# A causal attention stage rewritten around an exact row maximum, on eight cores

### What does this kernel compute?

```python
q = (x @ Wqa @ Wqb).reshape(b, s, H, D)
kv = (x @ Wkva @ Wkvb).reshape(b, s, KVH, D, 2)
k, v = (kv[..., 0], kv[..., 1])
q = _rope(q)
k = _rope(k)
...
scores = jnp.einsum('bhqd,bkhd->bhqk', q, k) * scale
causal = jnp.triu(jnp.ones((s, s), dtype=bool), k=1)
scores = jnp.where(causal[None, None], -jnp.inf, scores)
w = jax.nn.softmax(scores, axis=-1)
out = jnp.einsum('bhqk,bkhd->bqhd', w, v).reshape(b, s, E)
return out @ Wout + bout
```

### What does the change do?

The scores are computed twice. A first pass has queries on the partitions, and VectorE takes the maximum of each row from PSUM. Four small matmuls against a negated identity turn the maxima of a block into a row, which is copied into a 65th row of the queries; the keys get a row of ones there, so the second pass (keys on the partitions) gives the score less its maximum. The causal mask becomes a matmul of an identity with a table of 0 and -60000 that is added onto the 128 columns of the diagonal, in both passes. Diagonal tiles span just the columns that they need (512, 384, 256 and 128), with the 384 and the 128 packed into one tile of PSUM. The values stand beside 64 columns of ones, so that the sums leave the product on 64 partitions. VectorE evicts both halves of the result at once, ScalarE inverts the sums (a logarithm and an exponential), and GpSimd multiplies. The stage is one order of work over all heads: the first pass runs 9,216 columns ahead of the second. The load of the old masks and their casts are gone; two small tables are loaded at the start of the program. Some buffers elsewhere have new places.

```diff
+        self.c_id16 = take("c_id16", 128, BF16)
+        self.c_ng16 = take("c_ng16", 128, BF16)
+        self.c_up16 = take("c_up16", 128, BF16)
+        self.c_dn16 = take("c_dn16", 128, BF16)
...
-        self.QH = [sb(f"QH{h}", S, BF16, R(4096 * h), rows=64) for h in range(16)]
-        self.KG = [sb(f"KG{g}", S, BF16, R(65536 + 4096 * g), rows=64) for g in range(4)]
-        self.aVT = [sb(f"aVT{t}", 260, BF16, R(81920 + 544 * t)) for t in range(16)]
-        self.qlat = sb("qlat", S, BF16, R(90624), rows=64)
-        self.kvlat = sb("kvlat", S, BF16, R(94720), rows=32)
+        self.QH = [sb(f"QH{h}", S, BF16, R(4096 * h), rows=65) for h in range(16)]
+        self.KG = [sb(f"KG{g}", S, BF16, R(65536 + 4096 * g), rows=65) for g in range(4)]
+        self.aVT = [sb(f"aVT{t}", 768, BF16, R(81920 + 1536 * t)) for t in range(16)]
+        self.qlat = self.SCb
+        self.kvlat = sb("kvlat", S, BF16, self.off_sc3, rows=32)
...
-        self.M0 = [sb(f"M0_{p}", 512, BF16, R(98816 + 1024 * p)) for p in range(4)]
-        self.aPT = [sb(f"aPT{i}", 512, BF16, R(102912 + 1024 * i)) for i in range(4)]
-        self.aT64 = sb("aT64", 512, BF16, R(107008), rows=64)
-        self.aBCS = sb("aBCS", 512, F32, R(108032), rows=64)
+        self.aPT = [sb(f"aPT{i}", 512, BF16, R(106496 + 1024 * i)) for i in range(4)]
+        self.aO = [sb(f"aO{i}", 512, F32, R(110592 + 2048 * i)) for i in range(2)]
+        self.aRS = [sb(f"aRS{i}", 512, F32, R(114688 + 2048 * i)) for i in range(2)]
+        self.aMX = [sb(f"aMX{i}", 8, BF16, R(118784 + 32 * i)) for i in range(4)]
...
     def aproj_pool(self, g):
         for tt in range(16):
-            g.memset(self.aVT[tt][:].rearrange("p (g c) -> p g c", c=65)[:, :, 64:65], 1.0).then_inc(self.ap_one, 1)
+            g.memset(self.aVT[tt][:], 1.0).then_inc(self.ap_one, 1)
+        for k in range(4):
+            g.wait_ge(self.ap_one, 16 + k)
+            g.memset(self.KG[k][64:65, :], 1.0).then_inc(self.ap_one, 1)
...
     def aattn_pe(self, t):
         pA, pB = self.pA, self.pB
...
+        units, groups = self.aunits(), self.agroups()
+        maxima = {u[0]: u[6] for u in units if u[7]}
+        for what, k in self.aorder(units, groups):
+            if what == "scores":
+                n, h, b, c0, c1, col, count, last = units[k]
+                s0 = 1024 * (k % 2)
+                if k >= 2:
+                    t.wait_ge(self.at_mx, units[k - 2][6])
+                for x in range(c0, c1, 512):
+                    y = min(c1, x + 512)
+                    diag = y == 128 * (b + 1)
+                    m = t.matmul(pA[:, s0 + x - c0:s0 + y - c0], self.QH[h][0:64, 128 * b:128 * (b + 1)],
+                                 self.KG[h // 4][0:64, x:y], start=True, stop=not diag)
+                    if diag:
+                        m = t.matmul(pA[:, s0 + y - c0 - 128:s0 + y - c0], self.c_id16[:], self.c_up16[:],
+                                     start=False, stop=True)
+                m.then_inc(self.at_sp, 1)
+            elif what == "row":
+                t.wait_ge(self.at_mx, maxima[k])
+                if k >= 2:
+                    t.wait_ge(self.at_ev, k - 1)
+                for b in range(4):
+                    m = t.matmul(pB[0:1, 1024 + 512 * (k % 2) + 128 * b:1152 + 512 * (k % 2) + 128 * b],
+                                 self.aMX[k % 4][:, b:b + 1], self.c_ng16[:], start=True, stop=True)
+                m.then_inc(self.at_tp, 1)
+            elif what == "st":
+                n, h, qt, first, last, entries = groups[k]
+                s0 = 512 * (k % 2)
+                if first:
+                    t.wait_ge(self.at_row, n + 1)
+                if k >= 2:
+                    t.wait_ge(self.at_exp, k - 1)
+                for kc, col, q0, nq, diag in entries:
+                    m = t.matmul(pB[:, s0 + col:s0 + col + nq], self.KG[h // 4][0:65, 128 * kc:128 * (kc + 1)],
+                                 self.QH[h][0:65, 512 * qt + q0:512 * qt + q0 + nq], start=True, stop=not diag)
+                    if diag:
+                        m = t.matmul(pB[:, s0 + col:s0 + col + 128], self.c_id16[:], self.c_dn16[:], start=False,
+                                     stop=True)
+                m.then_inc(self.at_qk, 1)
+            else:
+                n, h, qt, first, last, entries = groups[k]
+                a0 = 1024 + 512 * (n % 2)
+                v0 = 192 * (h // 4) + (64 if h % 2 == 0 else 0)
+                t.wait_ge(self.at_exp, k + 1)
+                if first and n >= 2:
+                    t.wait_ge(self.at_ev, n - 1)
+                for kc, col, q0, nq, diag in entries:
+                    m = t.matmul(pB[:, a0 + q0:a0 + q0 + nq], self.aVT[kc][:, v0:v0 + 128],
+                                 self.aPT[k % 4][:, col:col + nq], start=first, stop=last)
+                m.then_inc(self.at_pv, 1)
     def aattn_act(self, s):
...
+        groups = self.agroups()
+        def inverse(n):
+            i, h = n % 2, n // 4
+            a, b = (64, 0) if h % 2 == 0 else (0, 64)
+            s.wait_ge(self.at_ev, n + 1)
+            if n >= 2:
+                s.wait_ge(self.at_out, n - 1)
+            s.activation(self.aRS[i][b:b + 64, :], self.aO[i][a:a + 64, :], AF.Ln).then_inc(self.at_na, 1)
+            s.wait_ge(self.at_na, 2 * n + 1)
+            s.activation(self.aRS[i][b:b + 64, :], self.aRS[i][b:b + 64, :], AF.Exp, scale=-1.0).then_inc(self.at_na, 1)
+        since = 0
+        for k, (n, h, qt, first, last, entries) in enumerate(groups):
+            since = 0 if first else since + 1
+            s0 = 512 * (k % 2)
+            width = sum(e[3] for e in entries)
             s.wait_ge(self.at_qk, k + 1)
             if k >= 4:
                 s.wait_ge(self.at_pv, k - 3)
...
+            s.activation(self.aPT[k % 4][:, 0:width], self.pB[:, s0:s0 + width], AF.Exp,
                          scale=0.125).then_inc(self.at_exp, 1)
...
+            if since == 2 and n >= 1:
+                inverse(n - 1)
+        inverse(63)
     def aattn_dve(self, v):
...
+        pA, pB = self.pA, self.pB
+        units, groups = self.aunits(), self.agroups()
+        for what, k in self.aorder(units, groups):
+            if what == "scores":
+                n, h, b, c0, c1, col, count, last = units[k]
+                s0 = 1024 * (k % 2)
+                mx = self.aMX[n % 4]
+                v.wait_ge(self.at_sp, k + 1)
+                if n >= 4 and units[k - 1][0] < n:
+                    v.wait_ge(self.at_tp, n - 3)
+                v.tensor_reduce(mx[:, col:col + 1], pA[:, s0:s0 + c1 - c0], axis=AX.X,
+                                op=ALU.max).then_inc(self.at_mx, 1)
+                if last and n % 4 >= 2:
+                    v.wait_ge(self.at_mx, count - 1)
+                    v.tensor_tensor(mx[:, 0:4], mx[:, 0:4], mx[:, 4:8], ALU.max).then_inc(self.at_mx, 1)
+            elif what == "row":
+                h, qt = k // 4, k % 4
+                p0 = 1024 + 512 * (k % 2)
+                v.wait_ge(self.at_tp, k + 1)
+                v.tensor_copy(self.QH[h][64:65, 512 * qt:512 * (qt + 1)],
+                              pB[0:1, p0:p0 + 512]).then_inc(self.at_row, 1)
+            elif what == "pv" and groups[k][4]:
+                n = groups[k][0]
+                a0 = 1024 + 512 * (n % 2)
                 v.wait_ge(self.at_pv, k + 1)
...
+                if n >= 2:
+                    v.wait_ge(self.at_out, n - 1)
+                v.tensor_copy(self.aO[n % 2][:], pB[:, a0:a0 + 512]).then_inc(self.at_ev, 1)
     def aattn_pool(self, g):
...
+        for n in range(64):
+            h, qt = n // 4, n % 4
+            i, a = n % 2, 64 * (h % 2)
+            g.wait_ge(self.at_na, 2 * n + 2)
+            if n >= 1:
+                g.wait_ge(self.at_out, n)
+            g.tensor_tensor(self.aATT[h // 2][a:a + 64, 512 * qt:512 * (qt + 1)], self.aO[i][a:a + 64, :],
+                            self.aRS[i][a:a + 64, :], ALU.mult).then_inc(self.at_out, 1)
...
+    def aunits(self):
+        out = []
+        count = 0
+        for n in range(64):
+            h, qt = n // 4, n % 4
+            for b in range(4 * qt, 4 * qt + 4):
+                width = 128 * (b + 1)
+                for half in range(2 if width > 1024 else 1):
+                    c0, c1 = 1024 * half, min(width, 1024 * (half + 1))
+                    last = b % 4 == 3 and c1 == width
+                    count += 2 if last and qt >= 2 else 1
+                    out.append((n, h, b, c0, c1, 4 * half + b % 4, count, last))
+        return out
+    def agroups(self):
+        out = []
+        for n in range(64):
+            h, qt = n // 4, n % 4
+            g = [[(kc, 0, 0, 512, False)] for kc in range(4 * qt)]
+            g.append([(4 * qt, 0, 0, 512, True)])
+            g.append([(4 * qt + 1, 0, 128, 384, True), (4 * qt + 3, 384, 384, 128, True)])
+            g.append([(4 * qt + 2, 0, 256, 256, True)])
+            for e, entries in enumerate(g):
```

(122 more changed lines are left out.)

### Where does the old version spend its time?

The page is one execution under the profiler, slowest core; times in us unless marked ns, Lnnn a source line. Parts: engine busy times, 40 slices in busy tenths (PEclk is TensorE's granted clock), DMA queues, the critical chain, the costliest instruction groups (busy, mean ns, idle before and its releaser), DMA issues.

```text
span 9095.4 us, 58299 instructions; the slowest of 8 cores (9055.4 to 9095.4 us)
## 1 busy us (share of the span) xinstructions
PE 4829.9 (53%) x15756; PEld 1675.0 (18%) x15756; DVE 2871.8 (32%) x4652; ACT 2111.7 (23%) x2914; POOL 702.5 (8%) x589
## 2 busy tenths in 40 slices
PE   3567666456665266635666436652755432554356
PEld 1111111121111122212111112220211111221122
DVE  4411111443332310023333320113122136555567
ACT  0244443222221222222222122210033221222200
POOL 0011110011110000001111000000000002110100
PEclk6555555665556698866555668885856665677588
DMA  2000001320002322241000233223100131111333
GB/s 89 5 0 0 0 0 56 113 55 0 1 0 83 101 73 83 86 124 33 1 1 1 83 109 90 87 81 139 33 0 1 56 111 39 67 64 69 132 116 107
DMA packets 172150, 520.38 MB, mean 57 GB/s; under 512 B 22656, under 2 KB 36128, under 8 KB 145984
## 3 DMA queue, kind: packets, MB, share of 16 engines
q1 hardware_dynamic: 171840, 516.65, 17.3%
HBM read 382.36 MB, written 117.44 MB: 55 GB/s over the span
## 4 chain that ended last, share of the span: by engine, by line
PE 35%; DVE 19%; DMA 18%; ACT 12%; issue 9%; POOL 6%; SPq 1%; DVEq 1%; ACTq 0%; POOLq 0%
DMA w2f<-l0f_w 5%; PE pA L1622 3%; PE pB L1004 3%; PE pA L1626 3%; POOL fPT L1509 3%; PE pA L1016 3%; DMA SC<-park_int 2%; DMA SIN<-park_silu 2%; PE pB L1389 2%; PE pB L1387 2%; PE pB L2177 2%; PE pB L1376 2%; ACT fPT L1419 1%; POOL aPT L1077 1%; PE pB L1008 1%
## 5 line engine op out<-in xcount | busy, mean ns | idle before, releaser
L1622 PE MATMUL pA<-LN,W1A 128*128 128x512 f16 (+1 forms) x1408 | 349.0, 393 | 548.6 <-DVE SC L1696 216.9
L1004 PE MATMUL pB<-aPT,aVT 128*65 128x512 f16 x640 | 399.8, 625 | 207.5 <-POOL aPT L1077 132.5
L1030 ACT ACTIVATE aPT<-pA 128x512 f16<-128x512 f32 x640 | 375.6, 597 | 574.6 <-PE pA L1016 574.5
L1419 ACT ACTIVATE fPT<-pB 128x512 bf16<-128x512 f32 x448 | 267.8, 598 | 557.3 <-PE pB L1389 552.2
L1376 PE MATMUL pB<-fPT,fVT 128*65 128x512 bf16 x448 | 276.1, 616 | 210.9 <-POOL fPT L1509 188.4
L1016 PE MATMUL pA<-QH,KG 64*128 64x512 f16 x640 | 375.3, 607 | 8.4 <-DVE M L1047 8.4
L1509 POOL TENSOR_TENSOR fPT<-fPT,M 128x512 bf16<-128x512 bf16 x224 | 257.7, 1150 | 1492.8 <-ACT fPT L1419 1492.8
L1636 PE MATMUL pA<-GT,w2b 128*128 128x512 f16 (+1 forms) x704 | 194.0, 400 | 290.2 <-ACT w2b L1666 289.6
L1626 PE MATMUL pA<-LN,W1G 128*128 128x512 f16 (+1 forms) x1408 | 338.1, 384 | 0.0
L1666 ACT CAST w2b<-w2f 128x512 f16<-128x512 f32 (+1 forms) x352 | 216.6, 618 | 410.3 <-DMA w2f<-l0f_w 403.2
L1387 PE MATMUL pB<-QP,KP 64*128 64x512 f16 x448 | 269.3, 601 | 63.4 <-ACT MRB L1413 63.4
(11 more groups left out here) (302 smaller groups left out, 7890.6 us busy)
## 6 DMA issues: line engine op xcount, KB each, us to landing
w2f<-l0f_w SPq DMA_DIRECT2D x336, 256.0 KB
park_main<-X SPq DMA_DIRECT2D x32, 1024.0 KB, 10.8
park_silu<-SILF SPq DMA_DIRECT2D x32, 1024.0 KB, 3.9
SIN<-park_silu SPq DMA_DIRECT2D x128, 256.0 KB, 2.9
X<-park_main SPq DMA_DIRECT2D x24, 1024.0 KB, 10.4
park_int<-INT SPq DMA_DIRECT2D x24, 1024.0 KB, 10.7
SC<-SC SPq DMA_DIRECT2D x64, 256.0 KB, 4.5
INT<-park_int SPq DMA_DIRECT2D x16, 1024.0 KB, 9.6
```

Source lines behind the costliest of these rows:

```text
L1004: t.matmul(pB[0:65, 512 * par:512 * par + 512], self.aVT[kc][:, 65 * g:65 * (g + 1)], self.aPT[i][:], start=first, stop=last).then_inc(sel ...
L1030: s.activation(self.aPT[i][:], self.pA[:, 512 * i:512 * (i + 1)], AF.Exp, scale=0.125).then_inc(self.at_exp, 1)
L1419: s.activation(self.fPT[i][:], pB[:, 1024 + 512 * i:1536 + 512 * i], AF.Exp).then_inc(f["fexp"], 1)
L1622: i = t.matmul(pA[0:m, col:col + 512], self.W1A[g][c][:, jo:jo + m], self.LN2[c][:, t0:t0 + 512], start=(c == 0), stop=(c == NCH - 1))
```

### How fast was the old version?

| what | us |
|---|---|
| median of 3 runs | 9155.37 |
| lowest and highest | 9145.22, 9210.41 |
| the profiled execution, its own time | 9097.0 |
| its span in the trace | 9095.4 |
| TensorE busy, over the span | 4829.9 (53%) |
| VectorE busy | 2871.8 (32%) |
| ScalarE busy | 2111.7 (23%) |

### What happened to the run time?

Change in run time: -3.5%.

The changed kernel takes 8858.38 us (median of 4 runs, 8825.39 to 8941.69) against 9152.18 us: 0.965 of the time before (95% interval 0.959 to 0.972), 294 us less. Medians are of all runs; ratios leave out the slow runs, in which one half of the chip took longer at a lower clock. The profiled execution took 8880.6 us, with a span of 8879.1 us on its slowest core, core 1.

The account below looks back on a forecast made before the run. TensorE's queue was taken to bound the stage: 821 us streaming + 269 us loads = 1,090 us. A clock raised part of the time gives near 930 us; with 5 us less for dropped masks, kernel 8,890 us, range 8,610 to 9,085.

Parts of the forecast that it names:

- a clock that did not rise: Attention stage: clock raised above 0.50 for part of the time, stage near 930 us; at 0.50 throughout, kernel about 9,055 us.
- weight loads: TensorE in the attention stage: about 0.10 us of load before each of 2,688 matmuls, 269 us beside 821 us of streaming.
- VectorE and ScalarE would not bound the stage: Attention stage at 1.2 GHz: VectorE some 375 us of maxima and 90 of copies, ScalarE about 410 us; neither bounds it.
- hint that matmuls which fill half the array: Old attention stage: clock 0.50 with TensorE 70% busy in half-array matmuls; feed-forward 0.85 at 64% busy with full ones.
- 650 for the full clock: Attention stage at full clock: TensorE needs some 545 us, waits between engines keep it near 650, kernel about 8,610 us.
- The way to slower: Clock stays 0.50, each of 64 blocks waits 4 us for maxima: stage 1,345 us, kernel 9,305 us; slower given 0.08.

### Why was the prediction right in its total and wrong in its reason?

The forecast was 8,890 us with a range of 8,610 to 9,085 us; the kernel took 8858.38 us, after 9152.18 us. The stage was forecast at 930 us and took 923. Two errors inside it cancelled: some 160 us were credited to a clock that did not rise, and weight loads were put 188 us too high. That the total came out this close is luck.

**The main cause.** TensorE's queue sets the length of the attention stage on both sides, and the change took out of it what TensorE stood through: waits for masks, for the sums and for exponentials were 362 us over the stage before, all waits after are about 36 us, and the f32 matmul that spread the sums, 122 us of busy time, is gone. This is read from the two traces; no run put the masks or the chain of the sums back one at a time. The order of work keeps the gain: with the same work in an order without lead (the first pass of each block right ahead of its second) TensorE waited 293 us again, 257 of them for the maxima, a wait that the kernel before did not have, and the stage took 1,092 us instead of 923. So the lead, by which the maxima are ready a block early, is worth at least 169 of the 274 us that the stage gained; at least, since the clock was higher in that run (0.59 against 0.50).

**The account.** The stage streams 278,528 columns more, at 1.2 GHz 232 us. Against them stand 326 us of waits, 122 us of f32 matmuls, and some 42 us of exposed weight loads (761 of them where there were 1,151, at 0.107 us): 232 - 326 - 122 - 42 = -258 us, where 274 were measured. The other 16 us stay open.

**The step that failed: the clock.** The prediction said that at a clock of 0.50 throughout the kernel would take about 9,055 us, and that a clock raised for part of the time would bring the stage from 1,090 to about 930 us and the kernel to 8,890. The clock was 0.50 in all stretches of the stage, with TensorE 96% busy, and the kernel still took 8,858 us.

**The term that was mis-sized: the weight loads.** The forecast put a load of 0.10 us in front of each of 2,688 matmuls (269 us) and 0.45 us of streaming behind it (821 us), 1,090 us in all. It took the 0.55 us per matmul of the old stage for the price of every matmul. In the old stage most loads were exposed because matmuls that contract over 64 rows and over 128 rows took turns. The new second pass contracts over 65 rows, since the maximum rides along as a row, and beside a matmul of 128 rows its load is hidden: matmuls of 512 columns start 0.43 us apart. Exposed loads remain where the first pass, with 64 rows, meets the others: 778 us of streaming, 761 x 0.107 = 81 us of loads and 36 us of waits make 895 of the 923 us measured. With the second pass put back to 64 rows, and all other work kept, the stage took 1,026 us; the kernel before with one row added and nothing else saved 65 us in the stage.

The Trainium skill says in "TensorEngine Tiling (Array Packing)", Key Properties: "Changing tiling mode (not just tile) drains the TensorE". The traces here agree, if matmuls over 64 rows count as another mode than those over 65 or 128, which no run shows by itself: 0.56 us from start to start across such a change and 0.43 us without one.

**What held.** The forecast that VectorE and ScalarE would not bound the stage at the lower clock held: VectorE was 48% busy and ScalarE 45%. Its hint that matmuls which fill half the array are why the old stage ran at 0.50 is borne out for the changed kernel: with both score passes padded with zeros to 128 rows, the clock rose to 0.98 on core 1 and the stage took 615 us there, where the forecast had put 650 for the full clock; that kernel took 8599.49 us, 0.943 of the time before. For the old stage it is not shown: with 65 rows in place of 64 it stayed at 0.50, and no run gave it 128.

The Trainium skill says in "TensorE: Matmul & The Clock Gate", Part 1, that the lower clock is the default and that activity of TensorE releases the higher one. Here the trace differs: by the profile TensorE was 96% busy over 900 us and stayed at 0.50, which is 1.2 GHz, and the measurement decides.

**The price inside the change.** The exact maximum is the dear part: without the first pass, and so without a maximum to subtract, the stage took 498 us and the kernel 8461.66 us. That is 425 us less than the changed stage, at a mean clock of 0.73.

The way to slower that the forecast named, 4 us of waiting for the maxima in each of 64 blocks, is what the lead prevents: without it these waits were 257 / 64 = 4.0 us a block.

### What carries over to other kernels?

Read the distance between the starts of matmuls, and ask of each exposed weight load what the matmul ahead of it had for rows, before the price of one stage is carried to another. If TensorE's queue is the limit, put the work whose result is awaited a block ahead of its use; here that lead alone was worth at least 169 us. Where a contraction over 64 rows stands between fuller ones, try padding it with rows of zeros: here it cost no columns and gave back about a third of the stage.

### What did the runs show of the hardware that was not expected?

In the changed kernel the granted clock rose with the rows of the contraction, zeros included, at the same columns each time: with a first pass over 64 rows it was 0.50 (TensorE 96% busy), over 65 rows 0.55 (92%), with both passes over 128 rows 0.98 on core 1 (74%; at the higher clock the same matmuls take less time). The rows are not all of it: the kernel before stayed at 0.50 with 65 rows in place of 64, and the changed kernel without its lead had 0.59 with its rows as they were. What the chip looks at is not settled by these runs; that rows of zeros suffice to raise the clock is. That a 65th row changes the cost of a neighbour's weight load was not expected either: 103 us of the stage for one row in the second pass.
